# Two kinds of ScalarE work exchanged inside one step of a software-pipelined attention stage

## The chip, the cores and the metric

The kernel runs on one core of a Trainium2 chip. The metric is the device time of one execution in microseconds (us). Before the change three runs took 799.63, 801.69 and 801.73 us; the median is 801.69 us. One further execution was recorded by the hardware profiler; all rows below are from it.

The engines are named as the profile names them: PE is TensorE (its weight loads are listed apart as PEld), DVE is VectorE, ACT is ScalarE, POOL is GpSimd, SP is SyncE. Each engine runs its own instruction list in the order written, and the lists are tied together by semaphores alone.

## The reference, cut to what matters

The input is 8 batches of 512 tokens of width 256. The network is a "macaron" block: a routed feed-forward, an attention, and the same routed feed-forward again, each added to its input.

```python
x = x + 0.5 * ffn(layernorm(x))      # top-1 of 8 experts, capacity 640 slots each
x = x + attn(layernorm(x))           # linear attention, 16 heads of 16
x = x + 0.5 * ffn(layernorm(x))      # same weights, routed anew

# attn, per head:
q, k, v = x @ Wq.T + bq, x @ Wk.T + bk, x @ Wv.T + bv
feat(t) = exp((t/4) @ R - 0.5 * sum((t/4)**2))
kv  = feat(k).T @ v
out = feat(q) @ kv / (sum(feat(q)) + 1e-8)
y   = out @ Wo.T + bo
```

The second feed-forward needs the layernorm of the attention's result, the gate's logits, a running count of the tokens of each expert, and a scatter of every token's row into its expert's slots. Those routing steps run inside the attention stage, batch by batch.

## The kernel before, in words

The program has three stages: the experts of the first feed-forward, the attention with the second routing, and the experts of the second feed-forward. Matrix products that need nearly full precision are made of three half-precision ones (high times high, high times low, low times high).

The attention stage is a pipeline over steps r = 0 to 9. Every engine has a function `attend(n, h, r)` which is called once a step (`steps(...)` at L752, L1015 and L1370; the middle steps run in a hardware loop of two steps a turn). What a step does is set by three flags: `early` (r < 8: projections and features of batch r), `late` (1 <= r <= 8: attention output of batch r-1, its residual sum, and the layernorm and transposes for its routing) and `placed` (r >= 2: gate, count and scatter of batch r-2). The order on each engine is the order in which the code is written; nothing is rearranged by a planner.

The names that the steps below touch:

- K's features: the last products of the `early` part on PE (L994 to L1001), into PSUM banks 6 and 7, four token tiles; the semaphore `s_fps` is raised after the second and after the fourth tile.
- K's exponentials: two ACT instructions of 128x512 (L746), one for each half of those banks. Each waits on `s_fps`; they raise `s_kt`. Q's exponentials are the two at L737.
- `route_norm` (L612): four ACT instructions at L620, one for each token tile, which normalise the rows of batch r-1 for its routing. The first waits on `s_rsh`, which DVE raises at L1061 at the end of that batch's statistics; each raises `s_rxn`.
- `tokens_T` (L904, matmuls at L910): PE's transposes of the next batch's tokens.
- `rows_T` (L787, matmuls at L796): PE's transposes of the normalised rows. It waits on `s_rxn` tile by tile.
- `route_evacuate` (L624): ACT copies those transposes out of PSUM (L631), when all of `rows_T` is done.
- the K-times-V product (L924 to L928, in the rows "ps<-rows_first" at L777): it opens the next step on PE and waits on `s_kt` for both halves.
- `logits` (L800): the gate's products, next on PE; they wait on `s_rxlo`, the low halves that DVE makes of the transposed rows (L1055).

On PE the order at the seam of two steps is: K's features, `tokens_T`, `rows_T`, then the next step's K-times-V product, `logits`, the attention output (L938), the counts (L823).

Of the kernel before, what the change touches and what calls it, by code (L numbers as in the profile page):

```python
# [28 lines left out]
def macaron_kernel(nc, x, Wq, bq, Wk, bk, Wv, bv, Wo, bo, R, wg, w1, b1, w2, b2, out):  # L29
    NBAT, SEQ, D = x.shape  # L30
# [19 lines left out]
    with ExitStack() as ctx:  # L50
# [140 lines left out]
        def tok_banks(b):  # L191
            return ps[:, b:b + 2, :].rearrange("p b (j d) -> p (b j) d", d=D)
# [141 lines left out]
        def route_rows(r):  # L334
            return rows_first[:, r, :, :] if r < NBAT else rows[r % 2]

        def route_xn(r):
            return xn_first[r % 4] if r < NBAT else r_xn[r % 2]
# [262 lines left out]
        def _(act):  # L601
# [10 lines left out]
            def route_norm(n, h, r):  # L612
                at = route_rows(r)
                act.wait_ge(s_rsh, n + 1)
                if r >= NBAT + 2:
                    act.wait_ge(s_rtp, n - 1)
                elif 4 <= r < NBAT:
                    act.wait_ge(s_rtp, n - 3)
                for j in range(NJ):
                    nc.scalar.activation(route_xn(r)[:, j, :], at[:, j, 0:D], ACT.Identity,  # L620
                                               scale=at[:, j, RSTD:RSTD + 1], bias=at[:, j, SHIFT:SHIFT + 1]
                                               ).then_inc(s_rxn, 1)

            def route_evacuate(n, h, r):  # L624
                act.wait_ge(s_rtp, n + 1)
                if r >= NBAT:
                    act.wait_ge(s_rlg, n)
                elif r >= 2:
                    act.wait_ge(s_rlg, n - 1)
                for k in range(KD):  # L630
                    nc.scalar.copy(route_xT(r)[0][:, k, :], ps[:, route_bank(r) + k, :]).then_inc(s_rxhi, 1)  # L631

            def route_exp(n, h, r):
                act.wait_ge(s_rdl, n + 1)
                if r >= 1:
                    act.wait_ge(s_rsum, n)
                nc.scalar.activation(r_ex[:, :, :], r_dl[:, :, :], ACT.Exp,
                                     scale=1.0 / W_SCALE).then_inc(s_rex, 1)
# [52 lines left out]
            def norm(n, h, r):  # L691
                act.wait_ge(s_ash, n + 1)
                if r >= 1:
                    act.wait_ge(s_atp, n)
                for j in range(NJ):
                    nc.scalar.activation(a_xn[:, j, :], x1[r % 2][:, j, :], ACT.Identity,
                                         scale=a_rs[:, j, 1:2], bias=a_rs[:, j, 0:1]).then_inc(s_axn, 1)

            def heads_in(n, r, i):
                c = QK_ORDER[i]  # L700
                act.wait_ge(s_qkps, 2 * KD * n + i + 1)
                if i == 0 and r >= 1:
                    act.wait_ge(s_fps, 2 * KD * n)
                nc.scalar.activation(qk_hi[:, c, :], ps[:, 4 + c, :], ACT.Identity,
                                     bias=qk_bias_up[:, c:c + 1]).then_inc(s_qkhi, 1)
                nc.scalar.activation(qk2[:, c, :], ps[:, 4 + c, :], ACT.Square, scale=1.0 / W_SCALE,
                                     bias=qk_bias[:, c:c + 1]).then_inc(s_qk2, 1)

            def attend(n, h, r):
                early, late, placed = r < NBAT, 1 <= r <= NBAT, r >= 2  # L710
                if early:
                    act.wait_ge(s_atp, n + 1)
                    if r >= 1:
                        act.wait_ge(s_vps, n)
                    for k in range(KD):
                        nc.scalar.copy(a_xT_hi[:, k, :], ps[:, k, :]).then_inc(s_axhi, 1)
                if placed:
                    route_exp(NBAT + n - 2, h, NBAT + r - 2)
                if early:
                    for i in range(3):  # L720
                        heads_in(n, r, i)
                if late:
                    act.wait_ge(s_otp, n)
                    if r >= 2:
                        act.wait_ge(s_yps, 2 * (n - 1))
                    for k in range(KD):
                        nc.scalar.copy(oT_hi[:, k, :], ps[:, k, :]).then_inc(s_ohi, 1)
                if early:
                    heads_in(n, r, 3)
                if r < NBAT - 1:  # L730
                    norm(n + 1, h, r + 1)
                if early:
                    for c in range(KD):
                        act.wait_ge(s_fps, 2 * KD * n + c + 1)
                        if c == 0 and r >= 2:
                            act.wait_ge(s_ops, n - 1)
                        nc.scalar.activation(qf[r % 2][:, c, :], ps[:, 4 + c, :], ACT.Exp,  # L737
                                             scale=1.0 / (W_SCALE * R_SCALE)).then_inc(s_f, 1)
                if late:
                    route_norm(NBAT + n - 1, h, NBAT + r - 1)  # L740
                if early:
                    for i in range(2):
                        act.wait_ge(s_fps, 2 * KD * n + KD + i + 1)
                        if i == 0 and r >= 2:
                            act.wait_ge(s_kvps, n - 1)
                        nc.scalar.activation(kt[r % 2][:, 2 * i:2 * i + 2, :], tok_banks(6)[:, 2 * i:2 * i + 2, :],  # L746
                                             ACT.Exp, scale=1.0 / (W_SCALE * R_SCALE)).then_inc(s_kt, 1)
                if late:
                    route_evacuate(NBAT + n - 1, h, NBAT + r - 1)

            norm(0, 0, 0)
            steps(act, 0, 3, NBAT - 1, NBAT + 2, attend)  # L752
            w1_high(E, E // 2, E)
            slots_T(E, E // 2, E)
# [648 lines left out]
```

## Time and profile before

| | before |
|---|---|
| median of three runs | 801.69 us |
| the profiled execution | 799.69 us |
| its span, first to last instruction | 797.6 us |
| PE busy | 713.8 us (89%) |
| DVE busy | 515.4 us (65%) |
| ACT busy | 383.2 us (48%) |
| POOL busy | 272.0 us (34%) |
| mean granted clock of PE | 0.956 |
| attention, from the first K-times-V product to the second experts | 345 to 559 us |

Times in the rows are microseconds from the start of the span. A busy engine is one whose instructions overlap that time; matmuls are pipelined and their ends are modelled, so the next matmul can start a little ahead of the end shown for the one before it. An entry in brackets, such as `[0.41 <-ACT rows_first L746]`, is the idle time of the engine ahead of that instruction and what ended it.

### The profile page before, as it was taken

What the parts mean: (1) busy time and instruction counts of PE and PEld (TensorE: products, weight loads), DVE (VectorE), ACT (ScalarE), POOL (GpSimd) and SP (SyncE); (2) the same over time, 40 slices, a digit from 0 to 9 for tenths busy, and PEclk for the clock granted to TensorE, in tenths of its full rate; (3) what the DMA queues carried; (4) which work ended last, traced back from release to release, by engine and by line L of the source; (5) the groups of instructions that cost most, each with busy time, mean ns of one, the idle gap of its engine ahead of it and who ended that gap; (6) DMA issues with size and microseconds to landing.
All of it is one profiled execution on the core that took longest, in us unless ns stands there. A gap on an engine that the chain in (4) does not pass through costs nothing.

```text
span 797.6 us, 15850 instructions
## 1 busy us (share of the span) xinstructions
PE 713.8 (89%) x5903; PEld 551.0 (69%) x5903; DVE 515.4 (65%) x1176; ACT 383.2 (48%) x616; POOL 272.0 (34%) x245
## 2 busy tenths in 40 slices
PE   3457799999999998999999999987999999999993
PEld 2343587787787776477877778653777777778873
DVE  5890467767767764457778676655666766876751
ACT  4640437545634741455555555522743753564450
POOL 4377223442451352100333213224052343244241
PEclk9658799999999999999999999997999999999997
DMA  9982995342342100701221011113122433333000
GB/s 306 331 283 106 312 341 174 109 145 88 105 158 72 39 28 27 264 28 54 80 81 43 26 53 34 54 54 112 62 88 82 143 106 96 109 106 120 8 1 1
DMA packets 63660, 88.25 MB, mean 111 GB/s; under 512 B 5485, under 2 KB 56049, under 8 KB 63416
## 3 DMA queue, kind: packets, MB, share of 16 engines
q1 hardware_dynamic: 56696, 74.05, 28.2%
q0 software_dynamic: 6912, 13.51, 4.9%
q8 instruction: 33, 0.54, 0.3%
q14 instruction: 19, 0.16, 0.1%
HBM read 59.20 MB, written 38.04 MB: 122 GB/s over the span
## 4 chain that ended last, share of the span: by engine, by line
PE 57%; DVE 20%; issue 8%; POOL 6%; ACT 4%; DMA 2%; SPq 0%; POOLq 0%; DVEq 0%; ACTq 0%
PE ps L869 18%; PE ps L883 18%; PE ps L888 9%; PE ps L777 8%; POOL routed L537 3%; DVE w_lo L1189 3%; DVE xs L1174 2%; DVE r_st L1038 2%; DVE arena L1203 1%; ACT r_xn_both L620 1%; DVE rows L1348 1%; PE ps L938 1%; ACT r_xn_both L676 1%; DVE arena L1310 1%; DVE a_st L1250 1%
## 5 line engine op out<-in xcount | busy, mean ns | idle before, releaser
L676 ACT ACTIVATE arena<-ps,b_cols 128x640 f16<-128x640 f32 x128 | 101.9, 796 | 198.0 <-PE ps L869 116.4
L1203 DVE TENSOR_TENSOR arena<-r_xn_both,arena 128x640 f16<-128x640 f32 x128 | 124.0, 983 | 67.6 <-ACT r_xn_both L676 67.6
L869 PE MATMUL ps<-xT_hi,w_hi 128*128 128x320 f16 x512 | 111.4, 299 | 0.3 <-DVE xT_lo L1197 0.3
L869 PE MATMUL ps<-xT_hi,w_lo 128*128 128x320 f16 x512 | 111.3, 299 | 0.0
L869 PE MATMUL ps<-xT_lo,w_hi 128*128 128x320 f16 x512 | 111.3, 299 | 0.0
L676 ACT ACTIVATE r_xn_both<-ps,b_cols 128x640 f32<-128x640 f32 x128 | 101.2, 791 | 0.0
L883 PE MATMUL ps<-w_hi,arena 128*128 128x256 f16 x640 | 83.0, 273 | 15.6 <-DVE w_lo L1189 13.0
L562 POOL DMA_INDIRECT x_rows<-y_rows,y_idx x40 | 41.0, 1025 | 153.1 <-DVE y_rows L1218 130.4
L562 POOL DMA_INDIRECT out_dram<-y_rows,y_idx x40 | 41.1, 1028 | 152.8 <-DVE y_rows L1218 129.6
L552 POOL TENSOR_SCALAR w_hi<-w_sb 128x1024 f16<-128x1024 f32 x32 | 88.6, 2798 | 0.3
L1212 DVE SCALAR_TENSOR_TENSOR y_b<-ps,b_sb 128x256 f32<-128x256 f32 x80 | 34.0, 425 | 78.8 <-PE ps L888 78.8
L888 PE MATMUL ps<-w_hi,arena 128*128 128x256 f16 x640 | 82.9, 273 | 0.0
L883 PE MATMUL ps<-w_lo,arena 128*128 128x256 f16 x640 | 82.9, 273 | 0.0
L883 PEld LDWEIGHTS ps<-w_hi,arena 128*128 128x128 f16 x640 | 61.3, 98 | 26.3 <-issue 14.9
L537 POOL DMA_INDIRECT routed<-rows,r_idx x32 | 31.8, 995 | 107.5 <-DVE r_idx L1129 73.8
L883 PEld LDWEIGHTS ps<-w_lo,arena 128*128 128x128 f16 x640 | 62.6, 98 | 7.3
L888 PEld LDWEIGHTS ps<-w_hi,arena 128*128 128x128 f16 x640 | 62.6, 98 | 7.2
L869 PEld LDWEIGHTS ps<-xT_hi,w_lo 128*128 128x128 f16 x512 | 50.1, 98 | 19.5
L869 PEld LDWEIGHTS ps<-xT_hi,w_hi 128*128 128x128 f16 x512 | 50.0, 98 | 19.6 <-issue 0.8
L869 PEld LDWEIGHTS ps<-xT_lo,w_hi 128*128 128x128 f16 x512 | 50.1, 98 | 19.4
L784 PE MATMUL ps<-wT_hi 128*128 128x512 f16 x190 | 48.1, 414 | 5.8 <-POOLq L534 4.2
L1174 DVE TENSOR_SCALAR xs<-xe 128x256 f32<-128x256 f32 x80 | 29.3, 433 | 29.7 <-DMA xe<-routed 29.7
(166 smaller groups left out, 1314.2 us busy)
## 6 DMA issues: line engine op xcount, KB each, us to landing
w_sb<-in_L_ffn_w_dram SPq DMA_DIRECT2D x32, 1024.0 KB, 5.4
routed<-filler SPq DMA_DIRECT2D x2, 5200.0 KB, 29.0
xe<-routed SPq DMA_DIRECT2D x14, 650.0 KB, 4.3
rows_first<-in_L_attn_x_dram SPq DMA_DIRECT2D x8, 512.0 KB, 7.1
out_dram<-rows SPq DMA_DIRECT2D x8, 512.0 KB, 3.0
x<-x_rows SPq DMA_DIRECT2D x7, 512.0 KB, 3.9
b_sb<-in_L_ffn_b_dram SPq DMA_DIRECT2D x1, 1024.0 KB, 12.1
xe<-routed SPq DMA_DIRECT2D x2, 390.0 KB, 3.5
```

The costliest lines, as they stand in the source:

```text
L537: pool.indirect_dma_start(routed[ph], bass.IndirectOffsetOnAxis(ap=route_idx(r)[:, j:j + 1], axis=0), route_rows(r)[:, j, :], None, bounds ...
L552: nc.gpsimd.tensor_scalar(w2_hi[:, i * FM // 2:(i + 1) * FM // 2, :], w2_sb[r % 2][:, i * FM // 2:(i + 1) * FM // 2, :], W_SCALE, None, AL ...
L562: pool.indirect_dma_start(after_ffn[ph], bass.IndirectOffsetOnAxis(ap=y_idx[r % 2][:, s:s + 1], axis=0), y_rows[r % 2][:, s, :], None, bou ...
L676: nc.scalar.activation(dst.rearrange("p (a t) -> p a t", a=2), ps[:, b:b + 2, 0:HALF], ACT.Relu, scale=H_SCALE / W_SCALE, bias=b1_cols[:, ...
L777: mm = nc.tensor.matmul(dst, stationary, moving, start=(i == 0), stop=(i == len(pairs) - 1))
L784: nc.tensor.matmul(ps[:, bank, :], wT_hi[:, 0, 0, 0:P], wT_hi[:, 0, :, :].rearrange("p k d -> p (k d)"), start=True, stop=True)
L869: mm = nc.tensor.matmul(ps[:, b + a, 0:HALF], w_part[:, k, m * P:(m + 1) * P], x_part[:, k, a * HALF:(a + 1) * HALF], start=(k == 0 and i ...
L883: nc.tensor.matmul(ps[:, b, 0:D], hT_hi[:, m, s * P:(s + 1) * P], w_part[:, m, :], start=(m == 0 and w_part is w2_hi), stop=False)
L888: mm = nc.tensor.matmul(ps[:, b, 0:D], hT_lo[:, m, s * P:(s + 1) * P], w2_hi[:, m, :], start=False, stop=(m == FM - 1))
L1174: nc.vector.tensor_scalar(xs[:, s, :], at[:, s, 0:D], at[:, s, RSTD:RSTD + 1], at[:, s, SHIFT:SHIFT + 1], ALU.mult, ALU.add).then_inc(s_xs, 1)
L1203: nc.vector.tensor_tensor(hT_lo[:, m, :], h_full[:, m % 2, :], hT_hi[:, m, :], ALU.subtract).then_inc(s_hlo, 1)
L1212: nc.vector.scalar_tensor_tensor(out=y_b[:, q, :], in0=ps[:, 4 + q, 0:D], scalar=1.0 / (H_SCALE * W_SCALE), in1=b2_sb[:, bass.ds(n - (r // ...
```

## The change

In ACT's `attend`, the block with K's two exponentials moves from behind the call of `route_norm` to ahead of it. `route_evacuate` stays behind both. No instruction is added or removed, and no other engine's list changes.

```diff
                         nc.scalar.activation(qf[r % 2][:, c, :], ps[:, 4 + c, :], ACT.Exp,
                                              scale=1.0 / (W_SCALE * R_SCALE)).then_inc(s_f, 1)
-                if late:
-                    route_norm(NBAT + n - 1, h, NBAT + r - 1)
                 if early:
                     for i in range(2):
                         act.wait_ge(s_fps, 2 * KD * n + KD + i + 1)
...
                         nc.scalar.activation(kt[r % 2][:, 2 * i:2 * i + 2, :], tok_banks(6)[:, 2 * i:2 * i + 2, :],
                                              ACT.Exp, scale=1.0 / (W_SCALE * R_SCALE)).then_inc(s_kt, 1)
+                if late:
+                    route_norm(NBAT + n - 1, h, NBAT + r - 1)
                 if late:
                     route_evacuate(NBAT + n - 1, h, NBAT + r - 1)
```

ACT's list in the looped steps, before and after; lines of the changed kernel are numbered two lower for the exponentials of K (L744 for L746).

```order
 L737 ACTIVATE rows_first<-ps 128x512 [waits s_ops,s_fps]
 L737 ACTIVATE rows_first<-ps 128x512 [waits s_fps]
+L744 ACTIVATE rows_first<-ps 128x512 [waits s_kvps,s_fps]
+L744 ACTIVATE rows_first<-ps 128x512 [waits s_fps]
 L614 REGISTER_ALU
 L620 ACTIVATE r_xn_both<-rows 128x256 [waits s_rtp,s_rsh]
 L620 ACTIVATE r_xn_both<-rows 128x256 x3
-L746 ACTIVATE rows_first<-ps 128x512 [waits s_kvps,s_fps]
-L746 ACTIVATE rows_first<-ps 128x512 [waits s_fps]
 L631 CAST r_xT_hi<-ps 128x512 [waits s_rlg,s_rtp]
```

The normalisation now stands behind both exponentials, and so behind their waits on `s_fps`; the same move is made in every step from r = 1 to r = 7.

PE's list at the seam of two steps of the loop, the same before and after, from the last three of `rows_T` to the first of `logits`:

```order
L796 MATMUL ps<-ident,r_xn_both 128x128
L796 MATMUL ps<-ident,r_xn_both 128x128 [waits s_rxn]
L796 MATMUL ps<-ident,r_xn_both 128x128
L325 UNCONDITIONAL_BRANCH
L325 ISA
L777 MATMUL ps<-rows_first 128x128 [waits s_v,s_kt]
L777 MATMUL ps<-rows_first 128x128 x7
L801 ISA
L803 REGISTER_ALU [waits s_rxlo]
L777 MATMUL ps<-wg_hi,r_xT_hi 128x8 [waits s_req,s_rdl]
```

Nothing moved here: the transposes that wait on `s_rxn` (raised by the normalisation) stand ahead of the product that waits on `s_kt` (raised by K's exponentials).

## Rows read from the trace of the kernel before

**Rows 1.** Windows, six steps: us, busy by engine (instructions), PEclk, DMA.

```profile
core 0: us, PE busy (x) PEld busy (x) DVE busy (x) ACT busy (x) POOL busy (x), PEclk, DMA share, GB/s
369.08:393.89 24.81, 24.67 (x216) 19.11 (x215) 18.61 (x57) 14.56 (x28) 7.34 (x8) 1.00 0.19 64
...
sum 149.41, PE 147.74 PEld 114.34 DVE 108.78 ACT 84.59 POOL 41.95; mean PE 24.62 PEld 19.06 DVE 18.13 ACT 14.10 POOL 6.99
```

**Rows 2.** Chain of waits at one seam: start us, us, what.

```profile
416.06 0.06 DVE rows L1061
...
416.65 1.57 ACT r_xn_both L620 x3
418.22 0.97 ACT rows_first L746 x2
```

**Rows 3.** Timeline of ACT there: start, us, instruction, [idle before].

```profile
413.09 1.07 ACT L737 ACTIVATE rows_first<-ps 128x512 f32<-128x512 f32 x2
416.14 2.08 ACT L620 ACTIVATE r_xn_both<-rows 128x256 f32<-128x256 f32 x4 [1.98 <-DVE rows L1061]
418.12 1.05 ACT L746 ACTIVATE rows_first<-ps 128x512 f32<-128x512 f32 x2
419.08 1.06 ACT L631 CAST r_xT_hi<-ps 128x512 f16<-128x512 f32 x2
```

**Rows 4.** Timeline of PE at the same seam and behind it.

```profile
416.64 0.44 PE L777 MATMUL ps<-minus_half_head,arena 128*128 128x128 f32 x2
416.92 1.04 PE L910 MATMUL ps<-ident,a_xn 128*128 128x128 f32 x8
417.79 1.04 PE L796 MATMUL ps<-ident,r_xn_both 128*128 128x128 f32 x8
419.23 2.05 PE L777 MATMUL ps<-rows_first 128*128 128x128 f32 x16 [0.41 <-ACT rows_first L746]
421.12 0.17 PE L777 MATMUL ps<-wg_hi,r_xT_hi 128*128 128x8 f16 x1
...
421.93 2.10 PE L938 MATMUL ps<-kv,rows_first 128*128 128x136 f32 x16
423.99 0.19 PE L823 MATMUL ps<-r_oh,upto 128*128 128x32 bf16 x1
```

**Rows 5.** Timelines of ACT and PE in step r = 0, without normalisation.

```profile
342.38 0.58 ACT L746 ACTIVATE rows_first<-ps 128x512 f32<-128x512 f32 x1
344.14 0.60 ACT L746 ACTIVATE rows_first<-ps 128x512 f32<-128x512 f32 x1 [1.18 <-PE ps L777]
...
343.94 1.04 PE L910 MATMUL ps<-ident,a_xn 128*128 128x128 f32 x8
```

**Rows 6.** Windows from K's last feature to K-times-V, seven seams.

```profile
367.18:369.08 1.90, 1.90 (x18) 1.68 (x16) 0.00 (x0) 1.85 (x4) 0.00 (x0) 1.00 0.00 0
...
516.94:518.49 1.55, 1.04 (x11) 0.80 (x9) 0.00 (x0) 1.55 (x5) 0.00 (x0) 1.00 0.00 0
sum 14.08, PE 12.48 PEld 10.83 DVE 0.00 ACT 13.99 POOL 0.00; mean PE 1.78 PEld 1.55 DVE 0.00 ACT 2.00 POOL 0.00
```

**Rows 7.** Timelines of ACT, PE, PEld and DVE in step r = 8.

```profile
535.82 2.08 ACT L620 ACTIVATE r_xn_both<-rows 128x256 f32<-128x256 f32 x4 [7.92 <-DVE rows L1061]
538.42 1.07 ACT L631 CAST r_xT_hi<-ps 128x512 f16<-128x512 f32 x2 [0.53 <-PE ps L796]
...
536.56 1.82 PE L796 MATMUL ps<-ident,r_xn_both 128*128 128x128 f32 x8 [1.09 <-ACT r_xn_both L620]
540.39 0.19 PE L777 MATMUL ps<-wg_hi,r_xT_hi 128*128 128x8 f16 x1 [2.00 <-DVE r_xT_lo L1055]
```

**Rows 8.** Timeline of DVE behind the seam.

```profile
423.74 0.19 DVE L1086 TENSOR_TENSOR r_oh<-r_sc,r_best 128x32 bf16<-128x32 f32 x1
```

**Rows 9.** Windows in the experts and at the end of the attention.

```profile
145.00:174.00 29.00, 27.61 (x230) 22.38 (x228) 20.67 (x33) 14.76 (x21) 10.72 (x7) 1.00 0.35 116
...
538.00:542.00 4.00, 1.41 (x34) 1.08 (x34) 1.81 (x6) 1.08 (x3) 0.00 (x0) 0.65 0.00 0
```

## The prediction

> **What bounds the kernel now.** I read four views, in this order. First the windows, one for each step of the attention stage: from one K-times-V product to the next a step takes some 25 us, and of six such steps, 149.41 us together, PE is busy for 147.74 at a granted clock of 1.00 [rows 1]. DVE and ACT are busy for far less. So in this stage PE is the bound and has under 0.3 us of idle time a step to give back.
>
> Second the chain of waits, which tells another tale: at the seam of two steps it runs through DVE's last statistic, ACT's normalisation, ACT's exponentials of K, and only then PE's K-times-V product [rows 2]. The reader should see that both are true at once. The chain follows what came last, and at this seam K's exponentials came last by 0.41 us; it does not say that PE had much room before that.
>
> Third the timelines of ACT and PE at one seam (the end of step r = 3) side by side. ACT finishes Q's exponentials at 414.16, sits idle for 1.98 us until DVE's statistic arrives, normalises four tiles from 416.14 to 418.22, and does K's exponentials from 418.12 to 419.17 [rows 3]. PE ends K's features, starts `tokens_T` at 416.92, `rows_T` at 417.79, and the K-times-V product at 419.23 [rows 4]. By F I mean the start of the first transpose behind K's features (416.92 here), by T the start of the K-times-V product (419.23). In all seven seams that the change touches, the stretches from F to T add up to 14.08 us, of which PE is busy for 12.48; the shortest is the last, which has no `tokens_T` [rows 6]. The idle remainder, 1.60 us, is nearly all the idle time that the steps have: elsewhere PE is dense.
>
> Fourth the same two timelines in step r = 0, where no normalisation stands between Q's and K's exponentials, as in the changed kernel everywhere. There the first half of K's exponentials follows Q's at once, but the second starts at 344.14, 0.20 us behind F = 343.94, having waited 1.18 us for PE [rows 5]. That wait is what the change puts ahead of the normalisation.
>
> **The change part by part.** Nothing is added or removed, and POOL, SP, DVE and PE keep their lists, so there are no instruction prices to weigh, only two kinds of waiting.
>
> *What goes.* K's exponentials no longer wait behind the normalisation. PE's wait on them goes: the part of F to T above the transposes themselves. Sixteen transposes take 2 x 0.87 = 1.74 us from first start to next start (417.79 - 416.92 for eight) [rows 4]. Six seams have sixteen and the last has eight, so the most that can go is 14.08 - 6 x 1.74 - 0.87 = 2.77 us.
>
> *What comes.* The normalisation now waits for the second half of K's features. Behind the waiting instruction on ACT stand the four normalisations, behind them `route_evacuate` and the copies of the next step's tokens. `rows_T` on PE waits for the normalisations, and the K-times-V product stands behind `rows_T` in PE's list. So the new time of that product, T', is worked out from F:
>
> - the second exponential of K starts at F + 0.20 [rows 5];
> - the normalisation starts 0.48 us later, the spacing of ACT's 128x512 instructions (two of them take from 418.12 to 419.08) [rows 3]: F + 0.68;
> - the four take 2.08 us to the end of the last [rows 3]: F + 2.76;
> - in step r = 8 `rows_T` is already held by the normalisation. Its last tile is ready at 535.82 + 2.08 = 537.90, and the transposes end at 536.56 + 1.82 = 538.38 [rows 7]. The next matmul can start 1.04 - 0.87 = 0.17 ahead of such an end [rows 4], that is at 538.21, or 0.31 to 0.32 behind the last normalisation.
>
> That gives T' = F + 3.08. Over seven seams 7 x 3.08 = 21.56 us, against 14.08 now: 7.48 us are added. The gain of 2.77 is inside this sum already, since T' is compared with the T of now, waits included.
>
> From T' to the next F nothing should shrink. DVE's statistic is there at 416.12 [rows 2], and the normalisation would start at 417.60, so the DVE and POOL part of the loop gains 1.5 us of slack which nobody uses; PE is dense there.
>
> *The logits.* `route_evacuate` starts when `rows_T` has ended, 538.42 - 537.90 = 0.52 behind the last normalisation, and the logits 540.39 - 538.42 = 1.97 later [rows 7]. From T' that is 0.52 - 0.32 + 1.97 = 2.17, while now they start 421.12 - 419.23 = 1.89 behind T [rows 4]: 0.28 late. Part is swallowed further on. The counts at 423.99 stand behind products that let them start at 421.93 + 2.10 - 0.17 = 423.86, and they wait until 423.93 for DVE's choice of expert, which stays where it is relative to T [rows 4, 8]. So 0.13 of the 0.28 goes under and 0.15 passes. Six steps x 0.15 and the last step, where DVE waits on the logits, x 0.28 give 1.18 us. Bounds: nothing (all hidden) and 7 x 0.28 = 1.96.
>
> *The sum.* 7.48 + 1.18 = 8.66 us. Bounds of the first term: if the exponential started at F itself, 7 x 0.20 = 1.4 less; if the extra waits and the weight load cost another 0.2 a seam, 1.4 more. So 6.1 to 10.8. The profiled execution took 799.69 us (span 797.6, 2.1 around it), which gives 808.35; two of the three runs shown lie 2.0 above it, and on their footing it is 810.4. I take the middle, 809.4.
>
> *A rule beside it.* The trace has the K-times-V product behind `rows_T` by start time at the seam [rows 4]. The Trainium skill, "TensorE: Matmul & The Clock Gate", section "Step-by-step: what each phase is for", says that PE pulls weight loads ahead but keeps matmuls in program order; the trace agrees. Could the product overtake, the sum would be -2.77 in place of +7.48.
>
> **The rivals.**
>
> *The loop through DVE, POOL and ACT sets the pace (faster).* For it: the chain of waits names K's exponentials (0.97 us) in every step, and they leave that loop. Seven times 0.97 would be 6.8 us, but PE's idle time allows only the 2.77. Time: 801.69 - 2.8 = 798.9. Against it: `rows_T` stands ahead of the product. It decides from the point where the last normalisation ends 0.32 before F + 1.74, at F + 1.42, against F + 2.76 by the sum.
>
> *The two waits fall together and nothing moves (no change).* K's exponentials would fit into ACT's idle 1.98 us if both halves of the features were there. The first half fits (in step r = 0 it follows Q's at once [rows 5]). The second would have to start 0.48 before 416.14, at 415.66, and its features come at 417.12: 1.46 us too late. Time: 800 to 802. The case that the change does not do what it says is this one too.
>
> *PE's clock falls (much slower).* The idle gap at each seam becomes 3.08 - 1.74 = 1.34 us. Late in the attention, where PE is busy for 1.41 of 4.00 us, the granted clock is 0.65; in the experts PE idles for 29.00 - 27.61 = 1.39 us a turn and keeps 1.00 [rows 9]. Fell it to the lower level, the K-times-V product alone would take twice its 1.89 us, seven times 1.89 = 13.2 more: 822.6. The experts' row is the nearer one and speaks against it. The same page, section "What's actually happening", says that PE is throttled by default and that only activity holds its faster clock, which would be this rival; the second of those rows agrees, the first shows that a gap of this size does not bring it on.
>
> **How the numbers follow.** The forecast (PE held at the seam) has 0.86, the faster rival 0.05, no change 0.06, the clock 0.03. A measurement of this kernel tells about 0.3%, some 2.4 us, from no change. The forecast and the clock lie above that: slower 0.89; same 0.06; faster 0.05. The bounds 6.1 and 10.8 set on 799.69 and on 801.7 reach from 805.8 to 812.5; for a share of the smaller effects I let the range begin at 804.5, and it ends at 812.5.
>
> **What would show each step right or wrong.** In the profile of the changed kernel the second exponential of K starts 0.2 us behind the start of `tokens_T`; the normalisation follows without an idle stretch put down to DVE's statistic; PE's wait at the seam is put down to the normalisation, at `rows_T`, not to K's exponentials; F to T is near 3.1 us in all seven seams (sum 21.6); the six steps take 26.0 to 26.3 us; the logits wait on DVE's low halves for some 0.2 to 0.3 us. The expert stages stay as they are. The prediction is wrong if F to T shrinks, if the rest of a step grows shorter by as much as the seam grows longer, or if the clock in the steps leaves 1.00.

## The result and the profile after

The changed kernel takes 809.01 us (median of six runs, 808.82 to 810.6), the kernel before 800.93 us (six runs, 799.63 to 803.01). The ratio is 1.0103 with a 95% interval of 1.0086 to 1.012: about 1% slower, 8.1 us by the medians. The profiled execution took 809.06 us with a span of 807.0 us.

The windows of the same six steps as in [rows 1], from one K-times-V product to the next; the columns are length, busy time of each engine with its instructions, granted clock, share of the DMA engines and GB/s:

```profile
371.16:397.19 26.03, 25.32 (x217) 19.01 (x216) 18.59 (x57) 14.62 (x27) 7.44 (x8) 1.00 0.18 62
...
423.31:449.61 26.30, 25.47 (x217) 19.02 (x216) 18.69 (x57) 14.65 (x28) 7.36 (x8) 1.00 0.15 52
...
501.74:527.66 25.92, 24.46 (x208) 18.29 (x208) 16.91 (x48) 12.67 (x23) 5.21 (x6) 1.00 0.12 42
sum 156.50, PE 151.62 PEld 113.73 DVE 108.70 ACT 85.49 POOL 41.99; mean PE 25.27 PEld 18.96 DVE 18.12 ACT 14.25 POOL 7.00
```

The six steps take 156.50 us where they took 149.41, and PE is idle for 4.88 us of it where it was for 1.67. (PE's busy time grows too, by 3.88 us, though its list is the same: a run of transposes that waits between its members is shown longer.) The clock stays at 1.00.

The same seam as in [rows 3, 4], the end of step r = 3: ACT's timeline, then PE's.

```profile
418.65 0.60 ACT L744 ACTIVATE rows_first<-ps 128x512 f32<-128x512 f32 x1 [1.18 <-PE ps L777]
420.42 0.60 ACT L744 ACTIVATE rows_first<-ps 128x512 f32<-128x512 f32 x1 [1.18 <-PE ps L777]
420.92 2.06 ACT L620 ACTIVATE r_xn_both<-rows 128x256 f32<-128x256 f32 x4
423.51 1.07 ACT L631 CAST r_xT_hi<-ps 128x512 f16<-128x512 f32 x2 [0.53 <-PE ps L796]
...
420.22 1.04 PE L910 MATMUL ps<-ident,a_xn 128*128 128x128 f32 x8
421.56 1.91 PE L796 MATMUL ps<-ident,r_xn_both 128*128 128x128 f32 x8 [0.30 <-ACT r_xn_both L620]
423.31 1.95 PE L777 MATMUL ps<-rows_first 128*128 128x128 f32 x16
425.47 0.18 PE L777 MATMUL ps<-wg_hi,r_xT_hi 128*128 128x8 f16 x1 [0.21 <-DVE r_xT_lo L1055]
```

Read it from the second line on: K's second exponential waits 1.18 us for PE and starts 0.20 behind `tokens_T`; the normalisation starts 0.70 behind F with no idle time of its own; PE's eight transposes of the rows last 1.91 us where they lasted 1.04; the K-times-V product starts 3.09 behind F; the logits wait for DVE. The chain of waits through this seam shows the same order without a DVE statistic or POOL in it:

```profile
415.98 4.42 PE ps L777 x42
...
420.92 2.07 ACT r_xn_both L620 x4
...
423.04 0.45 PE ps L796 x2
...
423.51 0.59 ACT r_xT_hi L631
...
424.73 0.69 DVE r_xT_lo L1055
...
425.47 0.95 PE ps L777 x32
```

All seven stretches from F to T together, against [rows 6]:

```profile
368.07:371.16 3.09, 2.59 (x19) 1.68 (x17) 0.00 (x0) 2.56 (x5) 0.00 (x0) 1.00 0.00 0
...
446.20:449.61 3.41, 2.80 (x18) 1.64 (x17) 0.00 (x0) 2.68 (x6) 0.00 (x0) 1.00 0.01 2
...
524.58:527.66 3.08, 1.71 (x10) 0.88 (x9) 0.00 (x0) 2.56 (x5) 0.00 (x0) 1.00 0.00 0
sum 22.03, PE 17.66 PEld 10.81 DVE 0.00 ACT 18.02 POOL 0.00; mean PE 2.52 PEld 1.54 DVE 0.00 ACT 2.57 POOL 0.00
```

22.03 us against 14.08: 7.95 of the loss is here. The seam's own waits, by the view of who waited for whom on PE, are now these (engine, line, waited for: us in total, times, longest):

```profile
PE ps L796 <- ACT r_xn_both L620: 3.2, 7, 1.3
PE ps L777 <- DVE r_xT_lo L1055: 1.1, 5, 0.3
```

The wait for K's exponentials, which stood there before [rows 4], is gone.

### The profile page after: what moved, and what is told of

The parts are those of the page before. It is cut to its first block, busy times and chain, and to the rows that moved or that the text cites. A ratio compares the mean times of both kernels' runs of the same rounds, so it can differ in the third digit from the quotient of the medians.

```text
span 807.0 us, 15850 instructions
## 1 busy us (share of the span) xinstructions
PE 722.0 (89%) x5903; PEld 553.1 (69%) x5903; DVE 515.5 (64%) x1176; ACT 384.2 (48%) x616; POOL 272.2 (34%) x245
## 4 chain that ended last, share of the span: by engine, by line
PE 68%; DVE 14%; issue 6%; ACT 4%; POOL 3%; DMA 2%; SPq 0%; POOLq 0%; DVEq 0%; ACTq 0%
PE ps L777 18%; PE ps L869 18%; PE ps L883 18%; PE ps L888 9%; DVE w_lo L1189 3%; DVE xs L1174 2%; ACT r_xn_both L620 2%; PE ps L938 2%; POOL routed L537 2%; DVE r_xT_lo L1055 2%; DVE arena L1203 1%; DVE r_st L1038 1%; ACT r_xn_both L676 1%; PE ps L967 1%; PE ps L850 1%
```

## The experiments

Two theories stood against each other. Theory A: the second half of K's exponentials waits for PE, the normalisation stands behind it, and all that needs the normalisation stands behind that. Rival B: the order of the two kinds of work on ACT costs by itself, through the 0.97 us of the exponentials ahead of the normalisation. A was put in two forms, one in which the K-times-V product is what is held, and A2, in which it is the row from the normalisation over the transposes, the copy and the low halves to the logits.

**Half of the exponentials ahead.**

```diff
-                if late:
-                    route_norm(NBAT + n - 1, h, NBAT + r - 1)
                 if early:
-                    for i in range(2):
+                    for i in (0,):
...
+                if late:
+                    route_norm(NBAT + n - 1, h, NBAT + r - 1)
+                if early:
+                    for i in (1,):
...
```

> Only the first half of K's exponentials goes ahead of the normalisation, the second stays behind it. Theory A (the wait for the second half of K's features holds the normalisation, the transposes of the rows and all that follows on PE): the first half has its features 1.6 us before F, so nothing is held, and K-times-V loses up to 0.48 us of its wait at each of seven seams, 2.4 us in all, of which up to 0.7 comes back because the logits then wait: 798 to 800 us against 801, ratio 0.9975. Rival B (any exponential ahead of the normalisation delays it, wait or no wait, by 0.48 each): half of the loss of the full change, about 4 us slower, ratio 1.005.

Measured: 799.11 us against 799.93, ratio 0.9982 (0.9971 to 0.9993): slightly faster. ACT's timeline at the same seam:

```profile
417.51 0.60 ACT L744 ACTIVATE rows_first<-ps 128x512 f32<-128x512 f32 x1 [1.18 <-PE ps L784]
418.31 2.08 ACT L620 ACTIVATE r_xn_both<-rows 128x256 f32<-128x256 f32 x4 [0.20 <-DVE rows L1068]
420.29 0.58 ACT L753 ACTIVATE rows_first<-ps 128x512 f32<-128x512 f32 x1
```

The kernel before has no wait of PE at the logits of these seams; here, as in the changed kernel, there is one:

```profile
PE ps L784 <- DVE r_xT_lo L1062: 1.0, 4, 0.4
```

The first exponential also waits 1.18 us, but inside ACT's idle time: the normalisation still waits 0.20 us for DVE's statistic, as before and unlike after. The next seam is the same; at the other five the normalisation starts directly behind the exponential, up to 0.46 us later relative to F than before. F to T is shorter at all seven (1.52 to 1.96 us, against 1.55 to 2.31 before). An exponential ahead of the normalisation costs nothing where its wait ends before, or little after, the statistic comes. Against B.

**The wait alone.**

```diff
                 if late:
+                    if early:
+                        act.wait_ge(s_fps, 2 * KD * n + 2 * KD)
                     route_norm(NBAT + n - 1, h, NBAT + r - 1)
```

> The order of the kernel before, but the normalisation also waits until all of K's features are there; the exponentials stay behind it. Theory A: the normalisation starts at F + 0.2, ends at F + 2.3, the exponentials end at F + 3.2, K-times-V starts at F + 3.3; seven seams of 3.3 against 14.1 give 9 us more, the logits wait no longer than before: about 809 to 810 us, ratio 1.011, as slow as the full change. Rival B (the exponentials' own 0.97 us ahead of the normalisation are what costs): they are not ahead here, so within 0.3% of the kernel before.

Measured: 810.12 us against 799.93, ratio 1.0114 (1.0091 to 1.0136). ACT's normalisation and PE at the seam, and PE's waits:

```profile
420.38 2.08 ACT L620 ACTIVATE r_xn_both<-rows 128x256 f32<-128x256 f32 x4 [3.09 <-PE ps L779]
...
420.05 1.04 PE L912 MATMUL ps<-ident,a_xn 128*128 128x128 f32 x8
421.04 1.92 PE L798 MATMUL ps<-ident,r_xn_both 128*128 128x128 f32 x8
423.48 2.05 PE L779 MATMUL ps<-rows_first 128*128 128x128 f32 x16 [0.52 <-ACT rows_first L748]
...
425.37 0.17 PE L779 MATMUL ps<-wg_hi,r_xT_hi 128*128 128x8 f16 x1
```

```profile
PE ps L779 <- ACT rows_first L748: 3.7, 7, 0.5
```

F to T is 3.43 us here, a little over the 3.3 that was expected (the normalisation starts 0.33 behind F, not 0.2), and the logits follow 1.89 us behind T, as in [rows 4]. With the exponentials where they were, the wait for K's features alone costs as much as the whole change. B falls.

**PE's K-times-V product ahead of the transposes**, in the changed kernel:

```diff
                 if placed:
+                    if r <= NBAT:
+                        pe.wait_ge(s_f, KD * n)
+                    rows_T(NBAT + n - 2, h, NBAT + r - 2)
                     logits(NBAT + n - 2, h, NBAT + r - 2)
...
-                if late:
-                    if early:
-                        pe.wait_ge(s_f, KD * (n + 1))
-                    rows_T(NBAT + b, h, NBAT + rb)
```

> The changed kernel, with PE's list altered: the K-times-V product of the next step now stands ahead of the transposes of the normalised rows, which follow it directly, ahead of the logits. Theory A in the form in which it was first put (the product's place behind the transposes is what costs): the product starts at F + 0.9, and 7.5 us come back and up to 2.8 more: 798 to 801 us, ratio about 0.998. Form A2 (what is held is the whole row of norm, transposes, copy, low halves and logits; the product only stands in it): logits come 2.49 us behind the last normalisation either way, at F + 5.25, and the time stays at 808 to 810 us, ratio 1.010.

Measured: 817.54 us against 799.93, ratio 1.0212 (1.0189 to 1.0234), slower than both forms of A had it. PE at the same seam, its waits, and the windows from F on:

```profile
420.19 1.04 PE L910 MATMUL ps<-ident,a_xn 128*128 128x128 f32 x8
421.06 2.03 PE L777 MATMUL ps<-rows_first 128*128 128x128 f32 x16
422.93 1.04 PE L796 MATMUL ps<-ident,r_xn_both 128*128 128x128 f32 x8
425.97 0.18 PE L777 MATMUL ps<-wg_hi,r_xT_hi 128*128 128x8 f16 x1 [2.00 <-DVE r_xT_lo L1054]
...
426.81 3.60 PE L941 MATMUL ps<-kv,rows_first 128*128 128x136 f32 x16
...
454.82 2.10 PE L941 MATMUL ps<-kv,rows_first 128*128 128x136 f32 x16
```

```profile
PE ps L777 <- DVE r_xT_lo L1054: 12.0, 6, 2.0
```

```profile
422.93:425.97 3.04, 1.04 (x11) 0.81 (x9) 1.35 (x3) 1.98 (x5) 0.00 (x0) 1.00 0.02 5
425.97:430.30 4.33, 4.33 (x51) 4.31 (x51) 2.72 (x11) 0.32 (x2) 0.00 (x0) 0.61 0.01 2
```

The product starts 0.87 us behind F, 2.2 us earlier than in the changed kernel, and the whole of it comes back: the logits now wait 2.00 us, 12.0 us in the six seams that the list covers and the same at the seventh. From F the logits start at 5.78 us, against 5.25 in the changed kernel and 4.20 before [rows 4]; the extra 0.53 is there because all eight transposes now follow the product, where six of them had been done while the last normalisation ran. Besides, PE's clock fell behind three of the seven gaps: the stretch behind this one has a mean of 0.61, and 0.55 over the attention output alone, so mostly the lower of the two levels (1.2 GHz, against 2.4 GHz at 1.00). Its 16 matmuls took 3.60 us there; in the next seam, behind the same gap, they took 2.10. Over the seven seams the logits come 3.35 us later behind F than in the changed kernel (0.34 to 0.54 each), and three attention outputs take 1.5 us longer: 7.9 us, of the 8.5 by which this kernel is slower than the changed one by the medians. The first form of A falls, A2 stands, with two costs that I had not put into its number.

**K's features ahead of Q's on PE**, and the exponentials in the order K, K, Q, normalisation, Q:

```diff
-            return 0 if r < NBAT and r % 2 == 0 else 4
+            return (0 if r % 2 == 0 else 4) if r < NBAT else 6
...
-                    if early:
-                        pe.wait_ge(s_f, KD * (n + 1))
+                    if early:
+                        pe.wait_ge(s_kt, 2 * (n + 1))
                     rows_T(NBAT + b, h, NBAT + rb)
```

The two loops of features on PE change places, with their thresholds of `s_fps`.

> K's exponentials ahead of the normalisation as in the change, but without their wait: PE makes K's features ahead of Q's, ACT does both of K's exponentials, Q's first, the normalisation, Q's second, and the transposes of the rows go to the banks of K's features, which are free by then, so that they don't wait for Q's. Theory A: no wait is left ahead of the normalisation; it ends near F + 1.3, the seam shrinks to the transposes alone (1.74 us, the last 0.87), 2.8 us less, some 0.7 of it given back at the logits: 798 to 800 us, ratio 0.9975. Rival B (the order of the two on ACT costs, whatever it waits for): near 805 to 809 us, ratio 1.005 to 1.01.

Measured: 799.37 us against 799.93, ratio 0.9983 (0.9971 to 0.9995). Both exponentials of K are ahead of the normalisation, as in the change, and the loss is gone with their wait. ACT's timeline at the seam (L737 is K's second exponential here, L744 Q's first), and PE's remaining waits of this kind, at the logits:

```profile
416.11 0.60 ACT L737 ACTIVATE rows_first<-ps 128x512 f32<-128x512 f32 x1 [0.44 <-PE ps L784]
417.62 0.60 ACT L744 ACTIVATE rows_first<-ps 128x512 f32<-128x512 f32 x1 [0.91 <-PE ps L784]
418.14 2.08 ACT L620 ACTIVATE r_xn_both<-rows 128x256 f32<-128x256 f32 x4
...
PE ps L784 <- DVE r_xT_lo L1061: 1.5, 6, 0.4
```

**The transposes by halves of the tokens.** What is left in both of the slightly faster kernels is the logits' wait. Here the first two tiles' transposes go to one PSUM bank and the other two to the next, so that the copy of the first pair runs while PE transposes the second. One kernel has this besides the first half of K's exponentials ahead, the other has it in the changed kernel.

```diff
                     for k in range(KD):
-                        mm = nc.tensor.transpose(ps[:, b + k, j * P:(j + 1) * P],
+                        at = k * 2 * P + (j % 2) * P
+                        mm = nc.tensor.transpose(ps[:, b + j // 2, at:at + P],
                                                  route_xn(r)[:, j, k * P:(k + 1) * P], ident[:, :])
-                mm.then_inc(s_rtp, 1)
+                    if j % 2 == 1:
+                        mm.then_inc(s_rth, 1)
...
-                for k in range(KD):
-                    nc.scalar.copy(route_xT(r)[0][:, k, :], ps[:, route_bank(r) + k, :]).then_inc(s_rxhi, 1)
+                for i in range(2):
+                    if i == 1:
+                        act.wait_ge(s_rth, 2 * n + 2)
+                    nc.scalar.copy(route_xT(r)[0][:, :, 2 * i * P:2 * (i + 1) * P],
+                                   ps[:, route_bank(r) + i, :].rearrange("p (k t) -> p k t", k=KD)).then_inc(s_rxhi, 1)
...
```

DVE's low halves (`route_low`) follow the same halves.

> As the run with the first half of K's exponentials ahead, and besides the transposes of the rows lie in PSUM by halves of the tokens, one bank each, so that the copy and the low half of the first two tiles start while PE transposes the other two. Theory A2 (the row from the normalisation through copy and low halves to the logits is what is held): the logits can start some 0.5 us earlier, their wait goes in all seven seams, and the routing before the first experts and the last step of the attention lose about 0.5 us each of their rows; 1.5 to 3 us less than with the first half ahead alone: 796 to 798 us, ratio 0.994 to 0.997. Rival B (the logits' wait is swallowed by the wait for DVE's choice of expert anyway): no further gain, ratio 0.998.

Measured: 796.58 us against 800.93, ratio 0.9946 (0.9929 to 0.9964), faster than the kernel before and than the version without the halves. ACT and PE at the seam, and the window of the step that ends there:

```profile
416.15 2.08 ACT L620 ACTIVATE r_xn_both<-rows 128x256 f32<-128x256 f32 x4 [0.28 <-DVE rows L1074]
418.13 0.58 ACT L756 ACTIVATE rows_first<-ps 128x512 f32<-128x512 f32 x1
...
416.85 1.04 PE L922 MATMUL ps<-ident,a_xn 128*128 128x128 f32 x8
417.72 1.04 PE L807 MATMUL ps<-ident,r_xn_both 128*128 128x128 f32 x8
418.76 2.05 PE L787 MATMUL ps<-rows_first 128*128 128x128 f32 x16
420.65 0.17 PE L787 MATMUL ps<-wg_hi,r_xT_hi 128*128 128x8 f16 x1
```

```profile
393.92:418.76 24.84, 24.80 (x217) 19.16 (x216) 18.84 (x57) 14.35 (x28) 7.52 (x8) 1.00 0.19 65
```

PE is busy for 24.80 of 24.84 us, and its list of waits names none at a seam. A little is left that the modelled ends of the matmuls cover: this seam takes 1.91 us from F to T, where the sixteen transposes need 1.74, and the product starts 0.05 behind the end of K's second exponential.

> The changed kernel with the transposes of the rows by halves of the tokens, as in the run before. Theory A: F to T stays at 3.1 us, since the last normalisation still holds the last two transposes; only the second term, the late logits (0.28 a seam, 0.15 passing), goes, 1 to 1.5 us, and about 1 us in the two places without a seam: 806.5 to 808 us, ratio 1.007 to 1.009. Rival B (the copy and the low halves are the larger part of what the change cost): F to T shrinks as well and the time falls to 803 us or less, ratio 1.004.

Measured: 806.83 us against 800.93, ratio 1.0068 (1.0049 to 1.0088). PE's waits at the seams:

```profile
PE ps L800 <- ACT r_xn_both L620: 3.2, 7, 1.3
```

The wait for the normalisation is what it was in the changed kernel, seven times, 3.2 us, and the wait at the logits is gone from the list. So the two terms of the loss can be taken apart: the late logits go, F to T stays (422.70 behind 419.61 is 3.09):

```profile
419.61 1.04 PE L915 MATMUL ps<-ident,a_xn 128*128 128x128 f32 x8
...
422.70 1.95 PE L780 MATMUL ps<-rows_first 128*128 128x128 f32 x16
```

By the medians this kernel is 2.2 us faster than the changed one. The profiled executions place 0.68 of it between the first K-times-V product and the last (345.34 to 526.61, 181.27 us against 181.95), with the seven stretches from F to T unchanged (22.05 against 22.03); where the rest lies is not shown. In the last seam of this execution PE's clock fell:

```profile
523.52:526.61 3.09, 1.72 (x11) 0.88 (x9) 0.00 (x0) 2.89 (x6) 0.00 (x0) 1.00 0.00 0
526.61:529.75 3.14, 3.14 (x19) 3.08 (x17) 1.34 (x2) 0.73 (x2) 0.00 (x0) 0.55 0.00 0
```

The first window is F to T, the second the K-times-V product behind it, whose 16 matmuls took 3.35 us where they took 1.95 in the changed kernel.

## Where the prediction held and where it failed

The forecast was 809.4 us, slower; measured were 809.01 us. By its steps:

- *PE bounds the stage* held. The version in which the profile shows no wait of PE at the seams gains 4.35 us over the kernel before by the medians; in the profiled executions the stage from the first K-times-V product to the last is 2.16 us shorter (171.52 against 173.68).
- *The second exponential of K at F + 0.20* held: 0.20. *The last normalisation's end at F + 2.76* held: 420.92 + 2.06 - 420.22 = 2.76. *T' = F + 3.08* held in six of seven seams (3.08 to 3.14). The remaining one, the fourth in order, took 3.41; it lies at the turn of the hardware loop on PE, a cost that the sum did not have. Together 22.03 us where 21.56 were worked out.
- *The logits* were mis-sized. Their wait is there in five seams, up to 0.3 us, but less of it passes than the 1.18 that was taken. From the first K-times-V product (345.71) to the last (527.66) the stage takes 181.95 us; before, between 344.81 and 518.49, it took 173.68. Of these 8.27 us 7.95 are the seams, and 0.32 is left for the rest of the steps; the span behind the last product is longer by 0.23 (807.0 - 527.66 = 279.34, against 797.6 - 518.49 = 279.11). So the term is 0.55 us, inside the bounds of 0 and 1.96 but under half of the value taken. The step "0.13 goes under and 0.15 passes" was read from one seam. At that seam the counts do start 0.15 later behind T (4.91 against 4.76), but from T to the next F the step is only 0.06 longer (22.89 against 22.83); over the six steps the difference lies between -0.02 and 0.14. The seams came out 0.47 over their term and the logits 0.63 under theirs: 8.50 against 8.66. That these two cancel is luck.
- *The footing* was a guess. Between the two profiled executions the span grew by 9.4 us, and 0.90 of that lies ahead of the stage: its first K-times-V product already starts 0.90 us later in the changed kernel, ahead of any instruction that moved. That is the scatter of single executions; in the runs with half of the exponentials ahead and with the product first, the same start lies at 347.25 and 344.75. With more runs the median of the kernel before is 800.93, where 801.69 was known.
- *The sentence on the overtaking product failed.* "Could the product overtake, the sum would be -2.77 in place of +7.48" took T for the thing that is held. Let past, the product ran 2.2 us earlier, and the kernel became slower still: the logits behind it wait for the same normalisation, the transposes now follow the product, and the clock fell behind three of the gaps. The forecast did not need that sentence. The rule of the Trainium skill beside it, in "TensorE: Matmul & The Clock Gate", section "Step-by-step: what each phase is for" (matmuls stay in program order), was not contradicted: in that run the order itself was changed.
- *The rivals.* The loop through DVE and POOL did get slack, as worked out: the normalisation has no idle time ahead of it in the profile after. Nothing came of it. (The prediction has K's exponentials in the chain of waits in every step; they stand in it at six of the seven seams, and at the first, 369.08, the chain runs on PE alone.) No fall of the clock in the profile of the changed kernel: 1.00 in all seven seams and behind them. But this rival is nearer than it was put, and "a gap of this size does not bring it on" holds for the experts' row and this profile, not in general. With the product first, PE was busy for 1.04 of 3.04 us at every seam, and the stretch behind had a clock of 0.60 or 0.61 three times and of 1.00 four times. In the changed kernel with the halves, the last seam, with PE busy for 1.72 of 3.09 us, was followed by 0.55; the same seam of the changed kernel, 1.71 of 3.08, was followed by 1.00. So the length of a gap does not decide alone, and what does is not shown here. "What's actually happening" of the same page of the Trainium skill, by which only activity holds the faster level, agrees with the falls; each of them followed a gap.

## What to carry to other kernels

Before an instruction is moved ahead on an in-order engine, look up when its own operands come: here one exponential fitted into idle time and gained a little, and the other carried a wait of its own ahead of everything behind it. A chain of waits names what came last; what moving it can gain is bounded by the idle time of the engine that bounds the stage, some 0.3 us a step here, while what it can cost is not bounded so. And when something is held, follow the row to its end before giving back one member of it: the product came early, and the logits came later still.

## What was not expected of the hardware

At the turn of the hardware loop on PE the K-times-V product started 0.3 us later than at the other seams: 3.41 us behind F, with 0.16 us that the profile puts down to no other engine. The row of PE there:

```profile
449.61 0.57 PE L777 MATMUL ps<-rows_first 128*128 128x128 f32 x3 [0.16 <-issue]
```

The same seam of the changed kernel with the halves has it too (0.17 us), and with half of the exponentials ahead this seam takes 1.96 us from F to T, the one behind it 1.75. That it is the loop's branch was not tried apart.

And PE's clock fell behind some gaps of 2.0 us and not behind others of the same length in one run (3.60 and 2.10 us for the same 16 matmuls, above), and at the last seam of the changed kernel with the halves it fell behind a gap that the changed kernel passed at 1.00.
